# A two-layer graph attention kernel: the segment maxima of three of four edge blocks transposed and scanned inside the edge stage

## What was changed

Three of the four blocks are transposed and scanned inside the edge stage. `pipelined` gets `stops`: places at which a loop is split and something is done in between. At groups 32, 60 and 88 TensorE transposes one block into the bank set that the next group uses, and goes on once VectorE and ScalarE have taken it; VectorE scans two heads at the stop four groups later and two more eight groups later, and joins twelve groups later. The block that is left is worked on in `weigh_edges` as before. The four tiles of the scans lie in `acc` now, the sums behind them; the two loads of `xl_in` move from the start of `weigh_edges` into the third stage, behind the row loads of groups 3 and 5; a copy of `isfirst` at the end of `weigh_edges` is gone; and in ScalarE's loop the copy of a group's linear parts comes one turn later, behind the load of the group four ahead instead of three.

```diff
-def pipelined(eng, n, stages, ahead=4, ring=2, unroll=1):
+def pipelined(eng, n, stages, ahead=4, ring=2, unroll=1, stops=()):
     last = n + max(lag for lag, _ in stages)
@@ -114,13 +114,19 @@
                     f(t, t % ring, t // ring)
     turns(0, first)
-    if count:
-        with eng.Fori(0, count) as i:
-            for par in range(body):
-                for lag, f in stages:
-                    c = first + par - lag
-                    f(body * i + c, c % ring, unroll * i + c // ring)
-    turns(first + count * body, last)
+    at, end = first, first + count * body
+    for stop, act in [*stops, (end, None)]:
+        assert at <= stop <= end and (stop - first) % body == 0
+        if stop > at:
+            with eng.Fori(0, (stop - at) // body) as i:
+                for par in range(body):
+                    for lag, f in stages:
+                        c = at + par - lag
+                        f(body * i + c, c % ring, unroll * i + c // ring)
+        at = stop
+        if act:
+            act()
+    turns(end, last)
...
-        acc1, acc1_odd = (accf[:, i * SUMS:(i + 1) * SUMS].rearrange("p (w h n) -> p w h n", w=NWP, h=2) for i in range(2))
+        SUMS0 = 4 * NB * H * P
+        acc1, acc1_odd = (accf[:, SUMS0 + i * SUMS:SUMS0 + (i + 1) * SUMS].rearrange("p (w h n) -> p w h n", w=NWP, h=2) for i in range(2))
...
+        SCAN = NB * H * P
+        v, sv, fw, bw = (accf[0:TB, i * SCAN:(i + 1) * SCAN].rearrange("p (b h e) -> p b h e", b=NB, h=H) for i in range(4))
+        assert 4 * SCAN <= NT * D - RINGC * XLW
+        s_vd = sem("l1_scan_v")
+        EARLY_BLOCKS = NB - 1
+        block_end = [-(-TB * (b + 1) // U) for b in range(EARLY_BLOCKS)]
...
+            PE_STOPS = [n + 3 + -(n + 3) % 4 for n in block_end]
...
-                    pipelined(act, NG, [(0, next_load), (LTR - 1, self_logits)], 2 * LTR, LTR)
+
+                    def take_self(b):
+                        act.wait_ge(scan["t1"], scan.base["t1"] + b + 1)
+                        nc.scalar.activation(sv[:, b].rearrange("p (k h) e -> p k (h e)", k=2), psum[0:TB, 2:4, 0:2 * P], ACT.Copy).then_inc(scan["sv"], 1)
+                    pipelined(act, NG, [(0, next_load), (LTR, self_logits)], 2 * LTR, LTR,
+                              stops=[(n + LTR, lambda b=b: take_self(b)) for b, n in enumerate(PE_STOPS)])
...
-                    pipelined(pe, NG, [(0, group)], 12, unroll=2)
+
+                    def transpose_logits(b):
+                        pe.wait_ge(s_lg, block_end[b])
+                        pe.wait_ge(s_pd, PE_STOPS[b] - 1)
+                        for h in range(H):
+                            for i in range(2):
+                                last = nc.tensor.transpose(psum[0:TB, 2 * i + h // 2, (h % 2) * P:(h % 2 + 1) * P],
+                                                           w9[:, b * TB:(b + 1) * TB, i * H + h], ident[:])
+                        last.then_inc(scan["t1"], 1)
+                        pe.wait_ge(s_vd, b + 1)
+                        pe.wait_ge(scan["sv"], scan.base["sv"] + b + 1)
+                    pipelined(pe, NG, [(0, group)], 12, unroll=2,
+                              stops=[(n, lambda b=b: transpose_logits(b)) for b, n in enumerate(PE_STOPS)])
...
-                        nc.vector.tensor_tensor(logits, logits, part[:, s], ALU.add)
+                        nc.vector.tensor_tensor(logits, logits, part[:, s], ALU.add).then_inc(s_lg, 1)
+
+                    link = Chain(dve, sem("l1_scan_chain"))
+
+                    def take_logits(b):
+                        dve.wait_ge(scan["t1"], scan.base["t1"] + b + 1)
+                        nc.vector.tensor_tensor(v[:, b].rearrange("p (k h) e -> p k h e", k=2),
+                                                psum[0:TB, 0:2, 0:2 * P].rearrange("p k (h e) -> p k h e", h=2),
+                                                bc(pen[:, b, :].unsqueeze(1).unsqueeze(1), [TB, 2, 2, P]), ALU.add)\
+                          .then_inc(s_vd, 1)
+
+                    def scan_heads(b, h0):
+                        dve.wait_ge(s_vd, b + 1)
+                        for h in (h0, h0 + 1):
+                            nc.vector.tensor_tensor_scan(fw[:, b, h, :], rs_f[:, b, :], v[:, b, h, :], -BIG, ALU.add, ALU.max)
+                            last = nc.vector.tensor_tensor_scan(bw[:, b, h, ::-1], rs_b[:, b, ::-1], v[:, b, h, ::-1], -BIG,
+                                                                ALU.add, ALU.max)
+                        link(last)
+
+                    def join(b):
+                        link(nc.vector.tensor_tensor(fw[:, b], fw[:, b], bw[:, b], ALU.max))
+                        dve.wait_ge(scan["sv"], scan.base["sv"] + b + 1)
+                        link(nc.vector.tensor_tensor(fw[:, b], fw[:, b], sv[:, b], ALU.max))
...
-                    pipelined(dve, NG, [(0, next_onehots), (1, reduce)], 4, LTR)
-
-
-        wu = accf[:, 2 * SUMS:][:, 0:KH * D].rearrange("p (k n) -> p k n", k=KH)
-        xl_in = accf[:, 2 * SUMS + KH * D:][:, 0:NWP * P].rearrange("p (w n) -> p w n", w=NWP)
+                    pipelined(dve, NG, [(0, next_onehots), (1, reduce)], 4, LTR,
+                              stops=[stop for b, n in enumerate(PE_STOPS) for stop in (
+                                  (n, lambda b=b: take_logits(b)), (n + 4, lambda b=b: scan_heads(b, 0)),
+                                  (n + 8, lambda b=b: scan_heads(b, 2)), (n + 12, lambda b=b: join(b)))])
...
-                for a in range(2):
-                    sp.dma_start(xl_in[WN * a:WN * (a + 1)],
-                                 xl_t[:, a * P:(a + 1) * P].rearrange("(w n) c -> n w c", n=WN)).then_inc(s_last[1], 16)
...
+                    def load_self(g, s, m):
+                        if isinstance(g, int) and g in (FIRST, FIRST + 2):
+                            a = (g - FIRST) // 2
+                            sp.dma_start(xl_in[WN * a:WN * (a + 1)],
+                                         xl_t[:, a * P:(a + 1) * P].rearrange("(w n) c -> n w c", n=WN))\
+                              .then_inc(s_last[1], 16)
+                    pipelined(sp, NG2, [(0, load), (0, load_self)], 6, 3)
...
-        v = sb("v", [TB, NB, H, P])
-        sv = sb("sv", [TB, NB, H, P])
-        fw = sb("fw", [TB, NB, H, P])
-        bw = sb("bw", [TB, NB, H, P])
+        v, sv, fw, bw = buffers
...
             def _(pe):
-                for b in range(NB):
+                for b in range(early, NB):
                     for h in range(H):
                         for i in range(2):
                             last = nc.tensor.transpose(psum[0:TB, 4 * i + b, h * P:(h + 1) * P],
...
                 nc.vector.memset(cb[:], -BIG)
-                for b in range(NB):
+                for b in range(early, NB):
                     dve.wait_ge(scan["t1"], scan.base["t1"] + b + 1)
                     link(nc.vector.tensor_tensor(v[:, b], psum[0:TB, b, :].rearrange("p (h e) -> p h e", h=H),
                                                  bc(pen[:, b, :].unsqueeze(1), [TB, H, P]), ALU.add))
-                for b in range(NB):
+                for b in range(early, NB):
                     for h in range(H):
                         nc.vector.tensor_tensor_scan(fw[:, b, h, :], rs_f[:, b, :], v[:, b, h, :], -BIG, ALU.add, ALU.max)
                         last = nc.vector.tensor_tensor_scan(bw[:, b, h, ::-1], rs_b[:, b, ::-1], v[:, b, h, ::-1], -BIG,
...
+                dve.wait_ge(scan["f1"], scan.base["f1"] + 1)
                 dve.wait_ge(scan["sv"], scan.base["sv"] + NB)
-                for b in range(NB):
+                for b in range(early, NB):
                     last = nc.vector.tensor_tensor(fw[:, b], fw[:, b], bw[:, b], ALU.max)
                 link(last)
-                for b in range(NB):
+                for b in range(early, NB):
                     last = nc.vector.tensor_tensor(fw[:, b], fw[:, b], sv[:, b], ALU.max)
                 link(last)
...
-                nc.vector.tensor_copy(w9[:, :, 2 * H], isfirst[:])
```

More of the change, by code:

```diff
@@ L1624, in gnn_kernel @@
             s_xe = [sem(f"q_xe{i}") for i in range(4)]
-            s_fetched, s_ot, s_pg, s_pr, s_sc, s_pd, s_pt, s_cast, s_sub = (sem("q_" + n) for n in
-                                                                            "fetched ot pg pr sc pd pt cast sub".split())
+            s_fetched, s_ot, s_pg, s_pr, s_sc, s_pd, s_pt, s_lg, s_cast, s_sub = (
+                sem("q_" + n) for n in "fetched ot pg pr sc pd pt lg cast sub".split())
+            PE_STOPS = [n + 3 + -(n + 3) % 4 for n in block_end]
             OLDEST = (NW - 1) // U
@@ L1774, in _ @@
                     dve.wait_ge(s_pr, 1)
-                    pipelined(dve, NG, [(0, next_onehots), (1, reduce)], 4, LTR)
-        wu = accf[:, 2 * SUMS:][:, 0:KH * D].rearrange("p (k n) -> p k n", k=KH)
-        xl_in = accf[:, 2 * SUMS + KH * D:][:, 0:NWP * P].rearrange("p (w n) -> p w n", w=NWP)
```

(15 more changed lines are left out.)

## What the kernel has to compute

```python
# layer 2, H = 4 heads of D = 64; the list of edges ends with one self loop for each node
xl = (x @ Wl).reshape(n, H, D)
xr = (x @ Wr).reshape(n, H, D)
msg = xl[src] + xr[dst]
act = jnp.where(msg > 0, msg, NEG_SLOPE * msg)
e = jnp.einsum('ehd,hd->eh', act, att)                # logits
m = jax.ops.segment_max(e, dst, num_segments=n)       # the maxima
p = jnp.exp(e - m[dst])
denom = jax.ops.segment_sum(p, dst, num_segments=n)
alpha = p / (denom[dst] + 1e-16)
out = jax.ops.segment_sum(alpha[..., None] * xl[src], dst, num_segments=n)
x = _layernorm(x + out.reshape(n, HID) @ W_up)
```

## Baseline

| | before |
|---|---|
| median of three runs | 2805.17 us |
| the profiled execution's own time | 2806.93 us |
| span of the profile | 2805.2 us |
| PE, DVE busy over the span | 1895.0 us (68%), 1563.2 us (56%) |
| POOL, ACT busy over the span | 1313.5 us (47%), 862.0 us (31%) |
| last gather of the edge stage issued, edge stage left | about 2357 us, 2428 us |
| `weigh_edges` | 2428 to about 2472 us |

### Profiler output for the unedited kernel

How to read it: one execution, slowest core, us unless ns; L and a number is a source line. 1 busy time by engine, 2 the same in 40 slices (tenths; PEclk the granted TensorE clock), 3 DMA queues, 4 the chain that set the end, 5 groups by cost and what they waited for, 6 DMA issues and landing times. The chain is left out here.

```text
span 2805.2 us, 52546 instructions
## 1 busy us (share of the span) xinstructions
PE 1895.0 (68%) x11779; PEld 1219.9 (43%) x11780; DVE 1563.2 (56%) x4158; ACT 862.0 (31%) x2922; POOL 1313.5 (47%) x1375
## 2 busy tenths in 40 slices
PE   5523119999867777777675985376776677567777
PEld 4201004444435555545454874254554445444433
DVE  5301006776745555555556995254444445788887
ACT  3000000000356666666655763000000000056655
POOL 1676760000066666665651115546666664167720
PEclk9756559999989999999997997598878878889989
DMA  8101002333078888888887983466766766578847
GB/s 300 43 4 22 15 9 83 94 92 89 27 265 292 293 293 291 295 291 287 290 287 240 322 278 112 132 183 187 193 192 191 196 187 188 153 228 298 289 128 228
DMA packets 256918, 532.20 MB, mean 190 GB/s; under 512 B 50197, under 2 KB 148638, under 8 KB 256790
## 3 DMA queue, kind: packets, MB, share of 16 engines
q0 software_dynamic: 95376, 276.01, 31.3%
q1 hardware_dynamic: 124150, 221.11, 24.1%
q10 hardware_dynamic: 37296, 33.96, 5.2%
HBM read 441.40 MB, written 102.49 MB: 194 GB/s over the span
## 5 line engine op out<-in xcount | busy, mean ns | idle before, releaser
L1249 ACT ACTIVATE wone<-onehot,w 128x64 f32<-128x64 f32 x1760 | 433.1, 334 | 280.9 <-DVE onehot L1295 171.0
L157 POOL DMA_INDIRECT acc<-xl_table,csrc x392 | 399.6, 1019 | 239.1 <-issue 111.4
L1266 PE MATMUL banks<-w_sb,wone 128*64 128x256 f32 x2368 | 345.4, 415 | 147.6 <-issue 46.6
L972 PE MATMUL banks<-w_sb,acc 128*128 128x512 f32 x768 | 378.0, 632 | 40.8 <-issue 40.7
L1727 PE MATMUL banks<-xr_parts,onehot_t 128*128 x1320 | 231.4, 320 | 224.3 <-issue 194.6
L157 POOL DMA_INDIRECT w_sb<-xp_table,isrc x296 | 294.3, 994 | 172.2 <-PE banks L1269 92.4
L1755 DVE SCALAR_TENSOR_TENSOR prod<-banks,att_relu 128x1024 f32<-128x1024 f32 x110 | 134.7, 1224 | 335.4 <-ACT w L1691 243.6
L1291 DVE TENSOR_TENSOR acc<-banks,acc 128x512 f32 x440 | 304.5, 692 | 0.3 <-issue 0.3
L157 POOL DMA_INDIRECT ga<-a_src_table,csrc x240 | 239.2, 997 | 95.2 <-issue 75.8
L1727 PEld LDWEIGHTS banks<-xr_parts,onehot_t 128*128 128x128 bf16 x1320 | 139.6, 106 | 325.3 <-issue 282.4
L1732 PE MATMUL banks<-acc,ident 128*128 x880 | 268.3, 456 | 12.4 <-issue 7.8
(11 more groups left out here) (325 smaller groups left out, 2831.7 us busy)
## 6 DMA issues: line engine op xcount, KB each, us to landing
edge_rows<-acc SPq DMA_DIRECT2D x440, 130.0 KB
rows<-edge_rows SPq DMA_DIRECT2D x55, 1040.0 KB, 4.9
lt_bc<-local_dst ACTq DMA_DIRECT2D x110, 128.0 KB
lt<-local_dst ACTq DMA_DIRECT2D x110, 128.0 KB
xp_table<-xp_st SPq DMA_DIRECT2D x25, 512.0 KB
w<-acc SPq DMA_DIRECT2D x100, 128.0 KB, 3.7
xpt<-xp_table SPq DMA_DIRECT2D x25, 512.0 KB, 5.0
x_table<-y POOLq DMA_DIRECT2D x25, 512.0 KB, 6.6
```

The lines of the kernel that those rows point to most:

```text
L157: return self.pool.indirect_dma_start(out, None, table, bass.IndirectOffsetOnAxis(ap=idx, axis=0), bounds_check=self.bound, oob_is_err=False)
L972: last = nc.tensor.matmul(psum[:, 2 * r + i], xT_all[:, u, k, :], w_sb[:, k, i * 512:(i + 1) * 512], start=(k == 0), stop=(k == KD - 1))
L1249: last = nc.scalar.activation(wone[:, s, j, h, :], onehot[:, s, j, :], ACT.Copy, scale=w9[:, bass.ds(g * U + j, 1), h:h + 1].rearrange("p ...
L1266: nc.tensor.matmul(psum[WN * a:WN * (a + 1), j, k * C:(k + 1) * C], wone[:, s, j, h, :], slots[r][:, j, h * C:(h + 1) * C], start=True, st ...
```

## Timing with the edit

Change in run time: +0.32%.

The kernel after took 2815.44 us, the kernel before 2805.31 us, each the median of 42 runs made side by side. The ratio is 1.0032, with a 95% interval from 1.0024 to 1.0041: the change makes the kernel about 9 us slower. Two of the 42 runs of the kernel after, at 3082 and 4935 us, are left out of the ratio.

What follows compares the result with a forecast made beforehand. It took one chain, mostly on VectorE, to bound `weigh_edges` and GpSimd's gathers to pace the edge stage. Sum: 2805.2 - 16.5 + 3 (stops) + 1 (scans) + 4 (loads) = 2796.7 us, range 2786 to 2811 us.

Steps and rivals of the forecast that it cites:

- The gain in the scan stage: `weigh_edges`: earlier scan start 4.7 us, 24 fewer scans 7.6, shorter joins 3.7, a copy some 0.5; together about 16.5 us off.
- The price of one stop: Edge stage: eight transposes 1.7 us, VectorE's 0.7 us and a one-hot tile built afterwards; 3 us a stop, 9 for three.
- two thirds of these 9 us would be absorbed: Edge stage: GpSimd sets the pace and all stops precede its last gather, so about 3 of 9 us remain.
- its strongest way to the other side: TensorE's loop paces the edge stage: stops 9 us, scans and joins 5, `xl_in` stalls 10; 2813 us; slower by over 0.3%: 0.19.
- The scans and joins: Edge stage, VectorE: the moved scans fit into VectorE's gaps and cost 1 us.
- The moved loads: Third stage: `xl_in` loads, 1600 KB each, stand before row loads of groups 4 and 6 in a ring of three; 4 us.

## Review

### Why the prediction was wrong

The main cause of the measured outcome: the change takes 16.9 us out of the stage that scans the maxima (`weigh_edges`), and pays 15.7 us in the third stage for the two moved loads of `xl_in` (the self rows, 1600 KB each) and 9.8 us in the edge stage for three stops of TensorE. Together with 1.2 us in the last stage this makes 9.8 us more. With the loads alone put back the third stage fell from 216.8 to 201.5 us; with the transposes at the stops, their copies and the waits for them left out the edge stage fell from 723.7 to 710.6 us; with both the kernel took 0.9941 of the time before.

The forecast was 2796.7 us; the kernel took 2815.4 us. Step by step:

- The gain in the scan stage, forecast as 16.5 us from three quarters of the transposes, scans and joins and one copy, was right: 16.9 us, from 44.9 to 28.0 us. It was on the path: with both costs taken away the kernel gained 16.6 us, with an interval from 10 to 23 us.
- The price of one stop, estimated as 3 us, was right as well: the groups behind the three stops run 3.9, 7.1 and 9.6 us late, some 3.2 us for a stop at the end.
- That two thirds of these 9 us would be absorbed, since GpSimd's gathers set the pace of the edge stage, was the first step that failed: nothing was absorbed, and the stage took 9.8 us more instead of the 4 us allowed for stops and scans together. The step rested on a row that said that the gathers waited only 0.8 us for TensorE's banks in 280 us. The same view has a row that should have been read with it:

```profile
POOL acc L157 <- remote: 45.1, 22, 2.2
```

"Remote" names no engine: no instruction was on record as ending close enough to the release. The timeline of the kernel before tells what it was. Here are two gathers that open a group, each with the product on VectorE ahead of it, and before the second the last matmuls of the group in question and ScalarE's copy that waited for them:

```profile
2296.50 1.23 DVE L1755 SCALAR_TENSOR_TENSOR prod<-banks,att_relu 128x1024 f32<-128x1024 f32 x1 [5.86 <-ACT w L1691]
...
2296.96 0.99 POOL L157 DMA_INDIRECT acc<-xl_table,csrc  x1 [3.28 <-PE banks L1732]
...
2308.58 2.02 PE L1732 MATMUL banks<-acc,ident 128*128 x8
...
2315.25 0.20 ACT L1691 ACTIVATE w<-banks 128x32 f32 x1 [9.02 <-remote]
...
2315.48 1.23 DVE L1755 SCALAR_TENSOR_TENSOR prod<-banks,att_relu 128x1024 f32<-128x1024 f32 x1 [5.65 <-ACT w L1691]
2315.94 0.99 POOL L157 DMA_INDIRECT acc<-xl_table,csrc  x1 [2.20 <-remote]
```

Both gathers start 0.46 us after the product of the group four behind them, the one put down to TensorE and the one put down to "remote". By the program gather group g may start only when TensorE is done with group g - 4 and that group's `edge_rows` are stored, since the ring of rows is full. The trace's semaphore events tell which of the two it was: TensorE's update came 0.8 us before each of the 22 gathers that waited for "remote". It goes by no name because it came late: here at 2315.13 us, 4.5 us after the recorded end of the group's last matmul. Of the 82 gather groups behind the ring's filling, 47 start 0.4 to 0.5 us after that product. So the gathers sat at the end of the ring: the product comes every 6.2 us (45 groups in 279.6 us), where GpSimd issues a group's gathers in 5.2 us when it need not wait. TensorE, with what VectorE and ScalarE do for it, set the pace. After the last gather the tail was as long as before, 73.2 against 72.6 us; it was the last gather itself that came 9.2 us later after the first (650.5 instead of 641.3 us). The forecast named this outcome as its strongest way to the other side and had its evidence at hand, the 16 groups still undone at the last gather: a TensorE that only followed the gathers would not have had 16 groups left.

- The scans and joins, allowed 1 us, cost nothing that shows: they lie in VectorE's gaps, and with them in place but no transposes the edge stage took 710.6 us, not longer than the 713.9 us before.
- The moved loads, allowed 4 us, were the second step that failed and the larger error: 15.7 us in the kernel after, and 16.4 us of stage time in the kernel before with this move alone, which as a whole ran 19 us slower. The allowance named the row loads of two groups that now stand behind the self rows, and priced nothing of what the self rows take of the DMA engines. That term was in reach. From 2495 to 2665 us the third stage before already keeps the DMA engines busy for 88% of the time, at 294 GB/s, and the self rows ask for 18.6 us of all of them, since they were seen to move at 176 GB/s. While they move, the idle 12% gives back some 2 us, so an estimate from these numbers is 16 us, and the products waited 17.8 us for their rows. The place where the loads ran for nothing stood in the DMA view of the kernel before: in `weigh_edges` no data moved in the last 9 us.
- The last stage, which the forecast left out, took 1.2 us more.

Measured against the forecast, the edge stage is 5.8 us over, the third stage 11.7 us, the last stage 1.2 us, the gain 0.4 us better: 18.3 of the 18.7 us by which the forecast was off.

Why the self rows move at 176 GB/s is not shown. Their packets have 512 bytes, where those at 403 to 426 GB/s right before them have about 4 KB, but each of the two loads also fills only 64 of the 128 partitions, where the others fill all. Of the first the Trainium skill says, in "DMA: Bandwidth & Descriptors", section Specifications, that 512 B is the smallest transfer for line rate. By that the small packets would not be the reason, and what the kernel before shows points the same way: early in it, from 25.7 to 29.9 us, packets of 512 bytes that go to 110 partitions took 27 ns each in the median, those of the self rows 51 ns. A load of the same bytes to 128 partitions was not tried.

What stays open is how the time within a stop is divided. The transposes of the stop before group 88 are recorded as ending at 2309.60 us, and the copies that waited for them start 3.0 us later; the copies end at 2313.41 us, and TensorE's next group starts 2.7 us after that. The late start of the copies is not peculiar to a stop: without any stop, in the kernel before, ScalarE's copy starts more than 2 us after the recorded end of its group in 38 of 105 groups, as in the rows above. The 2.7 us behind the copies are filled, at all three stops, by TensorE's sequencer, which loads the places of the next group's tiles only after its wait for the copies. Copies and these loads make 3.4 to 3.5 us at each stop, which fits the price of a stop; no run separates them. The runs show that the split of the loop is not in it (with the loops split and nothing done at the splits the kernel took 0.9998 of the time before), and that it goes when transposes, copies and waits go together. The last stage was 1.2 to 2.9 us longer in all kernels with the new layout of `acc`; why stays open.

### What to carry to other kernels

Before work is moved into a stage "because another engine sets its pace there", look at how full the ring between the two is: if the producer keeps starting right after the consumer frees a slot, the consumer is the pace, whatever name the wait carries, and a stop of it is paid in full, as all three were here. Price a moved transfer in time of all the DMA engines, bytes over the rate that this very transfer was seen to run at, and set it against the time that they are idle while it moves, not against the idle time of the whole stage: here that was 36 us (18% of 201.1 us), more than the 18.6 us asked for, and nearly all was paid even so, with a ring of three groups of rows to bridge the gap. Whether the loads in small pieces, spread over the stage, would have fitted in was not tried. Where buffers are shared to make room, the transfers that this pushes out of their shadow are part of the price. And judge by stages: here one saved 16.9 us, two lost 25.5, and the spans of the two profiles differed by 1.7.

### What the runs showed of the hardware that was not expected

The loads of the self rows, 512-byte packets into 64 partitions each, held the DMA engines as busy as others and moved 176 GB/s, against 403 to 426 GB/s right before them; in the kernel before and in the one with the loads put back nearly all slices of these loads read 174 to 180 GB/s. In the kernel before, a packet of 512 bytes to 64 partitions took 51 ns in the median, one of 512 bytes to 110 partitions 27 ns, one of 4096 or 4160 bytes to 128 partitions 159 or 161 ns.

The semaphore of a finished TensorE group was updated up to 4.5 us and more after the recorded end of its last matmul, so that the engines that waited for it seemed to wait for nobody. Why is not shown.

Splitting the loops of three engines, TensorE's and ScalarE's at three places and VectorE's at twelve, cost nothing that shows (ratio 0.9998, interval 0.9980 to 1.0017).

That TensorE has to wait at a stop for both copies is bound to the banks. The Trainium skill, "PSUM — Partial Sum Buffer", section "PSUM bank collisions raise a hardware error", says that two engines may not touch one bank in the same 32 partitions at once, even at different columns; by that, free columns beside the group's own would not let TensorE go on. No run here shows it.
